# Gate and up of four token blocks as seven block products per pair instead of eight

## What was changed

Blocks 0 to 3 keep their gate and up. Blocks 4 and 5, and 6 and 7, are two groups of 1024 tokens (a and b are the two blocks of a group). Gate and up, over the two halves of the 512 features, are the product of a 2 x 2 array of weights and a 2 x 2 array of activations. It is formed with seven products of 6 matmuls per chunk, not eight, and seven additions per chunk on VectorE. The weights' combinations T1 to T4 are made on VectorE under block 3 and stored to DRAM with the plain halves; each group loads them chunk by chunk (about 1.4 MB per chunk). The activations' combinations S1 to S4 are made ahead of each group. x2 of these blocks is turned by TensorE. The attention of both blocks of a group stands between groups, mixed with the down products of block 3 or of the previous group's block b, whose h is kept in DRAM. Block a's down runs within the chunks.

```diff
+        q_plan = [   # A attention, D down from kept h, X/Z turn x2, C combined weights, x low of x, + add, L/S layernorm
+            ("x0 x1 H D9 A0 x2 D10 A1 x3 C9 +0 A2 +1 J1 x4 A3 +2 +3 La x5 D0 Sa A4 +4 J2 x6 A5 +5 R0 J3 x7 X0 X1 A6 +6 X2 X3 A7 +7 Lb D1 D3 "
+             "Sb C10 D4 Z D6 R1 D7 W").split(),
+            ("A0 +0 x2 F Y A1 +1 x3 A2 +2 x4 A3 +3 La x5 D0 Sa A4 +4 x6 A5 +5 R0 x7 X0 X1 A6 +6 X2 X3 A7 +7 Lb D1 D2 Sb D3 D4 Z D5 R1 "
+             "D6 D7 D8 D9 D10 W").split(),
+            ("D0 F Y D1 D2 D3 D4 D5 D6 D7 D8 D9 D10 W").split(),
+        ]
+        PAIR_STEPS = [
+            {3: ["stats0"], 4: ["norm0", "split00"], 5: ["split01"], 6: ["split02", "join00", "stats1"],
...
+        PRODUCTS = (1, 6, 2, 7, 5, 4, 3)
+        SUMS = ("u2", "gate_a", "u3", "up_b", "u4", "gate_b", "up_a")
# DMA queue of ScalarE: the ring of weights
+            def load_ring(s, c):
...
+                    act.dma_start(ring_plain[e][i][:].rearrange("p k d -> p (k d)").bitcast(F32), plain_dram[c, i]).then_inc(ring_plain_loaded[e], 16)
...
+                    act.dma_start(ring_comb[e][i][:].rearrange("p k d -> p (k d)").bitcast(F32), comb_dram[c, i]).then_inc(ring_comb_loaded[e], 16)
# TensorE
+                    if kind == "A":
...
+                        pe.wait_ge(xt_lo_done, attention_count(q, j))
+                        if j >= 2:
+                            pe.wait_ge(x1_done, attention_count(q, j - 2))
...
+            def product(s, which, c):
...
+                for k in range(2):
...
+                    for i, (a, x) in enumerate(((wh, xh), (wl, xh), (wh, xl))):
+                        last = pe.matmul(p_bank(c, which)[0:n, :], a, x, start=(k == 0 and i == 0), stop=(k == 1 and i == 2))
+                last.then_inc(product_done, 1)
+            def seven_products(s):
+                for c in range(C):
...
+                    product(s, 1, c)
...
+                        pe.wait_ge(sum_made, sum_count(s, "u4", c - 1))
...
+                    product(s, 6, c)
...
+                        pe.wait_ge(sum_made, sum_count(s, "gate_b", c - 1))
...
+                    product(s, 2, c)
+                    if c:
+                        down_a_tile(s, c - 1, 0)
+                        down_a_tile(s, c - 1, 1)
+                        pe.wait_ge(sum_made, sum_count(s, "up_a", c - 1))
...
+                    product(s, 7, c)
+                    pe.wait_ge(p1_taken, C * s + c + 1)
...
+                    product(s, 5, c)
+                    if c:
+                        down_a_tile(s, c - 1, 2)
+                        down_a_tile(s, c - 1, 3)
...
+                    product(s, 4, c)
...
+                    product(s, 3, c)
+            ffn(third)
+            gate_up_only(fourth)
+            between(0)
+            for s in range(SUPERS):
+                seven_products(s)
+                between(s + 1)
# VectorE
+            def combine(c, step):
...
+                    dve.tensor_tensor(w_whole[c][:].rearrange("p k d -> p (k d)"), high, rest, ALU.add).then_inc(w_joined, 1)
...
+                    low(comb_lo[c][:], comb_whole[c][:], comb_hi[c][:]).then_inc(w_lo_done, 1)
+            def seven_products(s):
+                def finish_a(c):
...
+                    dve.tensor_tensor(ha_whole[0:n, :], p_bank(c, 3)[0:n, :], u2[0:n, :], ALU.add).then_inc(sum_made, 1)
...
+                    dve.tensor_tensor(ha_whole[0:n, :], ha_whole[0:n, :], silu_a[0:n, :], ALU.mult).then_inc(h_done, 1)
...
+                for c in range(C):
...
+                        finish_a(c - 1)
...
+                    dve.tensor_tensor(u2[0:n, :], p_bank(c, 6)[0:n, :], p1_kept[0:n, :], ALU.add).then_inc(sum_made, 1)
...
+                        low_a(c - 1)
...
+                    dve.tensor_tensor(silu_a[0:n, :], p_bank(c, 2)[0:n, :], p1_kept[0:n, :], ALU.add).then_inc(sum_made, 1)
+                    pair_steps(s + 1, c, ("norm", "spli"))
...
+                    dve.tensor_tensor(u3[0:n, :], p_bank(c, 7)[0:n, :], u2[0:n, :], ALU.add).then_inc(sum_made, 1)
...
+                    dve.tensor_tensor(up_b[0:n, :], p_bank(c, 5)[0:n, :], u3[0:n, :], ALU.add).then_inc(sum_made, 1)
+                    dve.tensor_tensor(u2[0:n, :], p_bank(c, 5)[0:n, :], u2[0:n, :], ALU.add).then_inc(sum_made, 1)
+                    pair_steps(s + 1, c, ("join", "stat"))
...
+                    dve.tensor_tensor(gate_b[0:n, :], p_bank(c, 4)[0:n, :], u3[0:n, :], ALU.add).then_inc(sum_made, 1)
...
+                    dve.tensor_tensor(hb_whole[0:n, :], up_b[0:n, :], gate_b[0:n, :], ALU.mult).then_inc(h_done, 1)
```

More of the change, by code:

```diff
@@ new lines, in preln_attention_ghost_ffn @@
+        xt_pair = [(at(f"xt_pair_hi{i}", w_at[0] + 6 * i, [P, K, P], F32R), at(f"xt_pair_lo{i}", w_at[0] + 6 * i + 2, [P, K, P], F32R))
+                   for i in range(2)]
+        early = [w_at[1], w_at[1] + 6, w_at[2], w_at[2] + 6, w_at[3]]
+        late = [156, 160, 164, 168, 172, 176]
+        h_slot = [(at(f"h_slot_hi{c}", kib, [P, BT], F32R), at(f"h_slot_lo{c}", kib + 2, [P, BT], F32R))
+                  for c, kib in enumerate(early + late)]
+        p1_kept = at("p1_kept", 156, [P, BT], F32)
@@ L216, in preln_attention_ghost_ffn @@
         h_stored = sem("h_stored")
-        h_loaded = [sem(f"h_loaded{i}") for i in range(7)]
+        h_loaded = [sem(f"h_loaded{i}") for i in range(C)]
         attn_done = sem("attn_done")
@@ L232, in preln_attention_ghost_ffn @@
         last_down_done = sem("last_down_done")
+        plain_stored = sem("plain_stored")
+        w_joined = sem("w_joined")
+        comb_step = sem("comb_step")
+        comb_stored = [sem(f"comb_stored{i}") for i in range(2)]
+        ring_plain_loaded = [sem(f"ring_plain_loaded{e}") for e in range(2)]
+        ring_comb_loaded = [sem(f"ring_comb_loaded{e}") for e in range(2)]
+        home_loaded = [sem(f"home_loaded{i}") for i in range(2)]
+        x2_kept = sem("x2_kept")
+        b_kept = sem("b_kept")
+        s_made = sem("s_made")
+        p1_taken = sem("p1_taken")
+        sum_made = sem("sum_made")
+        hb_lo_done = sem("hb_lo_done")
+        hb_stored = [sem(f"hb_stored{i}") for i in range(2)]
         y_added = sem("y_added")
@@ L584, in norm_count @@
             return NG + 2 if b.first else 2 * b.n + (9 if second else 8)
-        def every_block(run):
-            for n in range(2, NG):
-                run(Block(0, n))
+        third, fourth = Block(0, 2), Block(0, 3)
+        DIRECT = (2, 5, 8)
+        KEPT = [c for c in range(C - 2) if c not in DIRECT]
+        SUPERS = 2
+        NORMS = 16
+        q_plan = [
[5 more added lines that the diff above has]
+        ]
@@ new lines, in loads_of, with kept_count, tile_count, attention_count @@
+        def loads_of(q, c):
+            return 32 * (q + (1 if c in KEPT else 0) + (1 if c < 7 else 0) + (1 if 4 <= c < 7 else 0))
+        def kept_count(s, c):
+            return 32 * (len([k for k in KEPT if k % 2 == c % 2]) + s * len(range(c % 2, C, 2)) + c // 2 + 1)
+        def tile_count(q, i, t):
+            return T * (4 + 2 * q + i) + t + 1
+        def attention_count(q, j):
+            return tile_count(q, 0, 0) + j
+        def turned2_count(q, i, k):
+            return K * (3 + 2 * q + i) + k + 1
@@ new lines, in p_count, with sum_count, half_count @@
+        def p_count(s, which, c):
+            return LAST_ITEM + 7 * (C * s + c) + PRODUCTS.index(which) + 1
+        def sum_count(s, which, c):
+            return 7 * (C * s + c) + SUMS.index(which) + 1
+        def half_count(s, half, c):
+            return 4 * C + 2 * (C * s + c) + half + 1
+        down_order = []
+        for q_ in range(SUPERS + 1):
+            if q_:
+                down_order += [("a", q_ - 1, c) for c in range(C - 1)]
+            down_order += [("a", q_ - 1, C - 1) if step == "F" else ("b", q_, int(step[1:])) for step in q_plan[q_] if step[0] in "FD"]
@@ L591, in preln_attention_ghost_ffn, with down_count, y_count, p_pair @@
+        def down_count(side, group, c):
+            return 3 * C + len(DIRECT) + down_order.index((side, group, c)) + 1
+        def y_count(side, q, t):
+            return 3 * T + T * (2 * q - (side == "a")) + t + 1
+        def p_pair(c):
+            return bank[6:8] if c % 2 else bank[4:6]
+        def p_bank(c, which):
+            return bank[4 + (7 * c + PRODUCTS.index(which)) % 4]
+        def ring_count(s, c):
+            return 32 * (s * len(range(c % 2, C, 2)) + c // 2 + 1)
         blk = ctx.enter_context(nc.Block())
@@ L737, in _ @@
             reload_x(Block(0, 3))
[L738 to L747, removed]
+            turn_planes(fourth)
+            load_m(Block(0, 4))
@@ new lines, in _, with load_pair, load_home, keep_h @@
+            store(third)
+            def load_pair(q, i, n):
+                sp.dma_start(pair[i][:], xb_dram[n]).then_inc(x_loaded[i], 16)
+            def load_home(q, i):
+                sp.dma_start(homes[q][i][:], xb_dram[4 + 2 * q + i]).then_inc(home_loaded[i], 16)
```

(254 more changed lines are left out.)

386 lines of the change are left out of this document (380 added, 6 removed), and 4 rows, old and new, of the table PAIR_STEPS.

## The computation

```python
# x: (2, 2048, 512) f32; Wq, Wk, Wv, Wo: (512, 512); lut: 16 values
# gate_idx, up_idx: (1376, 512); down_idx: (512, 1376)
def attn(x):                       # "scores" are 512 x 512, over features
    q, k, v = x @ Wq, x @ Wk, x @ Wv
    w = softmax(q^T k / sqrt(16))
    return (w @ v^T)^T @ Wo
def ffn(x):
    g, u, d = lut[gate_idx], lut[up_idx], lut[down_idx]
    return (silu(x @ g^T) * (x @ u^T)) @ d^T
x = x + attn(layernorm(x))
out = x + ffn(layernorm(x))
```

## Baseline

| what | before |
|---|---|
| median of the timed runs | 1010.62 us |
| the profiled execution | 1010.19 us, span 1008.4 us, mean granted clock 0.997 |
| TensorE matmul busy | 980.1 us, 97% |
| VectorE busy | 546.4 us, 54% |
| ScalarE busy | 449.0 us, 45% |
| GpSimd busy | 141.6 us, 14% |
| DMA | 91.05 MB, mean 90 GB/s |
| 601 to 703 us: TensorE, VectorE, ScalarE, GpSimd busy | 102.00, 38.21, 23.64, 17.46 us |

### One profiled run, no edit

How to read it: one execution, slowest core, us unless ns; L and a number is a source line. 1 busy time by engine, 2 the same in 40 slices (tenths; PEclk the granted TensorE clock), 3 DMA queues, 4 the chain that set the end, 5 groups by cost and what they waited for, 6 DMA issues and landing times.

```text
span 1008.4 us, 12098 instructions
## 1 busy us (share of the span) xinstructions
PE 980.1 (97%) x4452; PEld 808.8 (80%) x4452; DVE 546.4 (54%) x1105; ACT 449.0 (45%) x720; POOL 141.6 (14%) x143
## 2 busy tenths in 40 slices
PE   5989989999999999999999999999999999999998
PEld 5878868787888778888888888888888888888886
DVE  6899999989999943332443244324432443243002
ACT  5899998888889821221222122212221222122111
POOL 2333300000000000111211121112111211121111
PEclk9999999999999999999999999999999999999999
DMA  7979912301111182221442034204420342031001
GB/s 238 223 193 138 150 50 94 115 22 51 50 51 53 66 333 95 93 63 21 84 167 63 21 84 167 63 21 84 167 63 21 83 167 63 21 84 43 1 1 42
DMA packets 98747, 91.05 MB, mean 90 GB/s; under 512 B 65072, under 2 KB 85440, under 8 KB 93632
## 3 DMA queue, kind: packets, MB, share of 16 engines
q1 hardware_dynamic: 84784, 76.63, 25.8%
q0 software_dynamic: 8864, 6.43, 5.2%
q10 hardware_dynamic: 5040, 7.21, 2.2%
HBM read 48.24 MB, written 35.59 MB: 83 GB/s over the span
## 4 chain that ended last, share of the span: by engine, by line
PE 76%; DVE 13%; issue 4%; ACT 4%; DMA 2%; POOL 1%; ACTq 0%; SPq 0%; DVEq 0%
PE bank L1094 45%; PE bank L1102 22%; PE bank L1036 8%; DVE part L1253 3%; DVE picked L1253 2%; DVE bn L1230 1%; ACT part L829 1%; DVE xg_lo L1272 1%; POOL rstd L785 1%; DMA idx_wide<-gate_scratch 1%; DMA xg<-in_L_attn_x 1%; DMA down_scratch<-in_L_ffn_down_idx 1%; DVE part L1297 1%; DMA idx_in<-idx_wide 1%; DVE w_lo L1272 0%
## 5 line engine op out<-in xcount | busy, mean ns | idle before, releaser
L1094 PE MATMUL bank<-x2t_hi,w_hi 128*128 128x512 f32 (+1 forms) x704 | 274.5, 390 | 3.2 <-DVE x2t_lo L1350 3.2
L1094 PE MATMUL bank<-x2t_lo,w_hi 128*128 128x512 f32 (+1 forms) x704 | 274.1, 389 | 0.0
L1094 PE MATMUL bank<-x2t_hi,w_lo 128*128 128x512 f32 (+1 forms) x704 | 274.1, 389 | 0.0
L1508 DVE TENSOR_TENSOR h_whole<-bank,h_silu 128x512 f32<-128x512 f32 (+1 forms) x66 | 45.6, 691 | 321.9 <-PE bank L1094 321.9
L829 ACT ACTIVATE part<-high_bit,lut,lut_step 128x512 f32<-128x512 uint8 x198 | 152.8, 810 | 9.6 <-DVE part L1253 7.9
L1094 PEld LDWEIGHTS bank<-x2t_hi,w_hi 128*128 128x128 f32 (+1 forms) x704 | 130.4, 185 | 33.0 <-issue 4.0
L1094 PEld LDWEIGHTS bank<-x2t_lo,w_hi 128*128 128x128 f32 (+1 forms) x704 | 130.5, 185 | 29.5
L1094 PEld LDWEIGHTS bank<-x2t_hi,w_lo 128*128 128x128 f32 (+1 forms) x704 | 130.5, 185 | 29.1
L780 POOL TENSOR_TENSOR h_lo<-h_whole,h_hi 128x512 fp32r<-128x512 f32 x60 | 84.3, 1405 | 482.0 <-ACT h_hi L1010 482.0
L1008 ACT ACTIVATE h_silu<-bank 128x512 f32<-128x512 f32 (+1 forms) x66 | 39.3, 596 | 226.0 <-PE bank L1094 226.0
L1102 PE MATMUL bank<-w_hi,h_hi 128*128 128x512 f32 (+1 forms) x324 | 126.7, 391 | 0.0
(11 more groups left out here) (156 smaller groups left out, 1325.4 us busy)
## 6 DMA issues: line engine op xcount, KB each, us to landing
x_planes_scratch<-x_planes SPq DMA_DIRECT2D x40, 256.0 KB, 2.2
xg<-in_L_attn_x ACTq DMA_DIRECT2D x5, 1024.0 KB, 5.8
m_hi<-m_scratch SPq DMA_DIRECT2D x5, 1024.0 KB, 7.1
m_lo<-m_scratch SPq DMA_DIRECT2D x5, 1024.0 KB, 9.2
x1a<-in_L_attn_x SPq DMA_DIRECT2D x4, 1024.0 KB, 4.8
out_dram<-x1a SPq DMA_DIRECT2D x4, 1024.0 KB, 3.9
x1b<-in_L_attn_x SPq DMA_DIRECT2D x3, 1024.0 KB, 4.9
out_dram<-x1b SPq DMA_DIRECT2D x3, 1024.0 KB, 3.9
```

Source lines behind the costliest of these rows:

```text
L1094: last = pe.matmul(tile[0:n, :], a, x, start=(k == 0 and j == 0), stop=(k == K - 1 and j == 2))
L1508: dve.tensor_tensor(h_whole[c % 2][0:n, :], bank[5][0:n, :], h_silu[c % 2][0:n, :], ALU.mult).then_inc(h_done, 1)
```

## On the chip

New time over old: 1.0292, so slower.

The changed kernel takes 1040.1 us (median of two runs, 1039.94 to 1040.25) against 1010.62 us before: 1.0292 times the time, 95% interval 1.0247 to 1.0336. It is 29.5 us slower, and 10 us above the upper end of the range.

What follows compares the result with a forecast made beforehand. TensorE was taken to set the end: 1010.6 - 30.1 + 9 = 989.5 us without new waits. Waits of 30 us together made 1019.5, or 1009.5 with a third hidden; predicted 1010 us, range 996 to 1030.

Steps and rivals of the forecast that it cites:

- The saving: TensorE: one block product of six matmuls fewer per chunk, 132 over 22 chunks, 30.1 us; 64 added transposes cost about 9 us.
- The doubled VectorE work under block 3: Block 3: VectorE's doubled work there was put at some 2 us of waits.
- The chunk's chain: Each chunk: VectorE and ScalarE operations after product 3 end about 0.5 us after TensorE's products 1, 6, 2; 11 us in all.
- The wait for chunk 9's combined weights: First group's attention: the third attention product waits for tile 0's add, behind VectorE's combining of chunk 9; 7.5 us.
- The statistics in the chunks of the first group: First group: statistics (4 x 0.68) and normalising (4 x 0.80) stand between VectorE's sums; 4 us.
- The start of group 0: Ahead of the first group: making the operands S1 to S4 costs 2.5 us.
- The hand-over at the groups' ends: At the ends of the groups: the hand-over costs 3 us.
- a third of the waits: Of 30 us of waits together, some doubted: with a third hidden, the time would be 1009.5 us.
- full sum: All waits, together 30 us, on top of the 989.5 us without new waits: 1019.5 us.
- The strongest way to slower: Chunks: loads of weights, the matrix and kept h come late, losing 1 us per chunk on top: 1033 us.

## Review

### Why the prediction was wrong

The kernel became 29.5 us slower (1.0292 times the time), because new waits on TensorE, with slower matmuls behind some of them, cost some 50 us where the saved matmuls, less the new transposes, give about 21. The largest cause is VectorE's combining of the weights under block 3: with it left out for chunks 0 to 8 the kernel took 1026.54 us instead of 1040.1. The second is four transfer issues on ScalarE ahead of block a's h (silu(gate) * up) in a chunk: with these issued later it took 1031.5 us. With both gone, and the combining of the last two chunks, it took 1014.39 us, still 1.0038 times the time before.

The forecast was 1010 us, 996 to 1030, most likely within 2%. Step by step:

- **The saving held.** 132 matmuls fewer at about 0.228 us, and 64 transposes more at some 9 us (measured 8.2), gave 989.5 us without any new wait. The trace has 4384 TensorE instructions instead of 4452, which is 132 less and 64 more. In the stretch between the groups, where the engines beside TensorE keep up, it lost nothing against its count: 59.9 us for 247 matmuls and 32 transposes that make 60.2.
- **The doubled VectorE work under block 3 was put at 2 us, with no working: this step failed.** It lost 12.7 us (83.55 us for 312 matmuls that take 70.8 at their spacing). TensorE waited 0.8 and 6.0 us for h and 3.6 us for the operand of the first attention product, and behind the 6.0 us 12 matmuls took 4.6 us instead of 2.7. Counting VectorE's work in the stretch is not enough: it was busy 68.28 us, about as long as TensorE's matmuls would take, but the combining begins only 11.6 us into the stretch, waits for a ScalarE cast of 1.05 us in each chunk, and stands between the products silu(gate) * up that free TensorE's banks. And the work was larger than a sum of durations taken elsewhere: the split of x took 1.61 to 1.78 us in six of its seven tiles here instead of 0.69, because GpSimd forms h's low half beside it. With that low half left out there the whole took 1033.68 us, 6.4 less, 6.0 of it in block 3; about 1 us of that is GpSimd's own operation, for which TensorE waited.
- **The chunk's chain was put at 0.5 us: too little, as one link was missing.** The forecast had TensorE wait in each chunk for VectorE and ScalarE to form block a's h. A chunk took 13.13 us, where 54 matmuls take 12.26: 0.87 lost. The chain named, over the sum u2 to the low half, is worth about 0.3 us: with the loads issued later a chunk takes 12.60. The missing link, 0.53 us a chunk, is ScalarE's own time for issuing four loads, three of them, 0.45 us each, between the copy of product 1 and the high half of h; the forecast's chain has no time for it. The Trainium skill says on its page "DMA: Bandwidth & Descriptors", under "Issuing engines are not separate DMA queues", that the time to initiate a transfer is usually small relative to the transfer itself. The trace agrees on the ratio (0.45 us beside 7.2 us to landing for the larger loads), and yet these issues on the path cost 8.6 us over the 18 chunks that have them.
- **The wait for chunk 9's combined weights was forecast at 7.5 us and measured at 7.3.** The chain that the forecast named held: with VectorE's combining left out for chunks 9 and 10 the wait was still 3.9 us, for the halves of x, ScalarE's cast and the add, and the whole fell by 2.5 us to 1037.63.
- **Slower matmuls after a pause were not in the sum.** In the 57.5 us of the first attention the granted clock was 0.91: behind the 7.3 us without work matmuls began 0.43 us apart, at a granted clock of 0.50 (the lower of its two levels, 1.2 GHz), until 618.1 us, so that 24 took 7.55 us instead of 5.45, and behind the pause ahead of the attention 12 took 4.4 instead of 2.7 (596.86 to 601.30 us). That is 3.8 us by these rows, the larger part of what the 7.3 us leave of the 12.6 us lost in this stretch; the 1.9 us behind the pause in block 3 come on top.
- **The statistics in the chunks of the first group** were put at 4 us. Three chunks of group 0 took 14.25, 14.08 and 13.43 us instead of 13.13: 2.4 us at most, as in the first of them TensorE also waited 1.4 us for a load of the ring. The start of group 0, put at 2.5 us, lost 0.9 us for the operands and 2.3 us more at product 4 of the first chunk, where VectorE still had outputs to add. The hand-over at the groups' ends, put at 3 us, took 1.7 and 1.1 us.
- **The forecast hid a third of the waits on doubt alone.** Its own full sum was 1019.5 us, nearer to the outcome than the 1010 it gave; nothing in the profile hid them, and the combining and the issues removed together gave their single gains in full (1014.39 us, where adding gives 1015.4).
- **The strongest way to slower, late loads from DRAM, did not come about**, though the time went to that side. DMA moved 172.61 MB instead of 91.05, and the ring loads 1.8 MB a chunk (two of 512 KB, two of 384 KB) rather than 1.4, but TensorE waited 1.4 us in all for it, and 1.5 us with the loads issued later.

What stays open: with all the combining left out and the loads issued later, the kernel (1014.39 us) still lies 25 us above the sum without waits. Of these the wait of 3.9 us, the statistics, the group's start, 0.3 us a chunk, and waits of 2.3 and 1.3 us for loads of the folded matrix and of the ring are seen in the traces; the rest was not taken apart. Other places for the combining or the ring's loads were not tried.

### What to carry to other kernels

A product scheme that saves matmuls pays with elementwise work: place that work by the stretch in which it stands, and count there the start it must wait for, its hand-overs to other engines and what slows it, not only its sum against TensorE's. Starting a transfer costs the issuing engine time in its order of work (here 0.45 us each); when the engine also makes an operand that TensorE waits for, issue behind that operand. When waits have been found in the order of the program and nothing in the profile hides them, keep them in the forecast whole.

### What the runs showed of the hardware

VectorE's 16-bit copy stood still while GpSimd's operation ran, instead of merely slowing down. VectorE and GpSimd in block 3 of the changed kernel (timeline: start us, us, engine, line, operation):

```profile
585.22 1.23 DVE L1900 TENSOR_TENSOR comb_lo<-comb_whole,comb_hi 128x1024 fp32r<-128x1024 f32 x1 [0.51 <-ACT comb_hi L1324]
585.79 1.81 POOL L1063 TENSOR_TENSOR h_lo<-h_whole,h_hi 128x512 fp32r<-128x512 f32 x1 [5.63 <-ACT h_hi L1357]
586.36 1.78 DVE L2201 COPY x_planes<-pair_b 128x1024 uint16<-128x1024 uint16 x1
```

GpSimd's operation ends at 587.60 us, the copy at 588.14, 0.54 us later: a little less than the 0.69 us that the copy takes alone. The six copies of block 3 that met such an operation all ended 0.54 to 0.56 us behind it; with GpSimd's low half of h left out all seven copies took 0.69 us. The Trainium skill describes this on its page "SBUF — State Buffer", under "Who interferes with whom": a VectorE copy in a mode that takes both ports and a GpSimd operation lock each other out, and the one that comes second waits for the whole instruction of the first. The trace agrees for this pair.
